# Zero-padded key operands read from scratch memory in causal attention, in one block with a routed feed-forward

**Profile.** The page is one execution under the profiler, slowest core; times in us unless marked ns, Lnnn a source line. Parts: engine busy times, 40 slices in busy tenths (PEclk is TensorE's granted clock), DMA queues, the critical chain, the costliest instruction groups (busy, mean ns, idle before and its releaser), DMA issues. The chain is left out here.

```text
span 770.6 us, 15723 instructions
## 1 busy us (share of the span) xinstructions
PE 612.9 (80%) x4488; PEld 444.1 (58%) x4489; DVE 573.2 (74%) x1283; ACT 426.2 (55%) x765; POOL 404.0 (52%) x592
## 2 busy tenths in 40 slices
PE   3778899999999999999965444048999999999910
PEld 2444555555555555555554433037888888888810
DVE  5967888888888888888517997984666666666687
ACT  2653677777777777777821233124555555555532
POOL 5120455555555555555627544356666666666435
PEclk9985999999999999999987555578999999999965
DMA  5010122222222222222278910001111111111165
GB/s 144 0 26 21 46 67 66 69 69 63 62 69 69 69 69 69 69 68 71 60 196 220 329 57 30 0 0 42 49 46 46 44 44 46 46 45 46 34 180 158
DMA packets 50886, 55.94 MB, mean 73 GB/s; under 512 B 7456, under 2 KB 32544, under 8 KB 50848
## 3 DMA queue, kind: packets, MB, share of 16 engines
q1 hardware_dynamic: 45168, 44.91, 20.6%
q0 software_dynamic: 4672, 9.45, 4.5%
q10 hardware_dynamic: 1008, 1.11, 0.6%
HBM read 25.04 MB, written 17.56 MB: 55 GB/s over the span
## 5 line engine op out<-in xcount | busy, mean ns | idle before, releaser
L450 DVE TENSOR_REDUCE b_row_max<-b_max_ps 128x1 f32<-128x512 f32 (+2 forms) x384 | 175.1, 508 | 48.9 <-PE b_max_ps L486 43.6
L642 POOL TENSOR_SCALAR_AFFINE_SELECT b_probs<-b_probs 128x256 f32<-128x256 f32 (+1 forms) x320 | 109.2, 369 | 160.3 <-ACT b_probs L596 160.0
L596 ACT ACTIVATE b_probs<-b_ab_ps 128x1024 f32<-128x1024 f32 x128 | 128.8, 1020 | 27.4 <-PE b_ab_ps L509 27.3
L484 PE MATMUL b_max_ps<-k_bf,q_own 128*128 (+4 forms) x512 | 127.6, 315 | 9.6 <-DVE b_above L457 4.3
L484 PEld LDWEIGHTS b_max_ps<-k_bf,q_own 128*128 128x128 bf16 x512 | 50.4, 98 | 91.3 <-DVE b_row_max L450 52.2
L1220 POOL DMA_INDIRECT y_rows<-d_y,dst x72 | 70.9, 985 | 55.5 <-DVE d_y L1387 55.5
L486 PE MATMUL b_max_ps<-b_above,b_ident_bf 128*128 128x128 bf16 x512 | 97.2, 226 | 0.0
L509 PE MATMUL b_ab_ps<-q_pack,b_k_own 128*128 128x512 f32 (+2 forms) x384 | 92.8, 350 | 1.0 <-POOL b_k_own L636 0.4
L1373 DVE TENSOR_TENSOR d_g<-d_silu,d_ps 128x512 f32<-128x512 f32 x72 | 49.5, 688 | 53.7 <-ACT d_silu L1321 36.9
L531 PE MATMUL b_o_ps<-b_probs,v_aug 128*32 128x512 f32 (+3 forms) x1024 | 87.6, 441 | 2.4 <-POOL b_probs L642 2.4
L1214 POOL DMA_INDIRECT d_h<-h_rows,src x72 | 69.7, 969 | 31.7 <-issue 21.5
(11 more groups left out here) (200 smaller groups left out, 1255.9 us busy)
## 6 DMA issues: line engine op xcount, KB each, us to landing
sums<-out_T SPq DMA_DIRECT2D x32, 256.0 KB, 2.0
k_pack<-k_hi SPq DMA_DIRECT2D x64, 64.0 KB, 2.0
q_pack<-q_hi SPq DMA_DIRECT2D x64, 64.0 KB
w_lo<-in_w_T SPq DMA_DIRECT2D x4, 1024.0 KB, 8.9
d_y_both<-y_rows SPq DMA_DIRECT2D x8, 512.0 KB, 7.2
a_x<-in_x SPq DMA_DIRECT2D x4, 512.0 KB, 8.2
k_pack<-k_lo SPq DMA_DIRECT2D x32, 64.0 KB, 1.9
q_pack<-q_lo SPq DMA_DIRECT2D x32, 64.0 KB
```

The costliest lines, as they stand in the source:

```text
L450: last = nc.vector.reduce_max(row_max[:, par, i, j:j + 1], bank[:, c:c + 128 * (i + 1)], AX.X)
L484: nc.tensor.matmul(bank[:, c:c + 128 * (i + 1)], q_own[:, gv, j, i * 128:(i + 1) * 128], k_bf[:, bass.ds(bv * L, 128 * (i + 1))], start=Tr ...
L596: nc.scalar.activation(probs[:, par, pair, 1024 * j:1024 * (j + 1)], ab_ps[:, 1024 * j:1024 * (j + 1)], ACT.Exp, scale=scale).then_inc(exp ...
L642: nc.gpsimd.affine_select(out=p, in_=p, pattern=pattern, compare_op=ALU.is_ge, fill=0.0, base=0, channel_multiplier=-1).then_inc(masked, 1)
```

**Timings so far.**

| | before |
|---|---|
| median of 3 runs | 771.47 us (767.74 to 774.65) |
| the profiled execution | 772.35 us, its span 770.6 us |
| TensorE matmul busy | 612.9 us (80%) |
| TensorE weight load busy | 444.1 us (58%) |
| VectorE busy | 573.2 us (74%) |
| ScalarE busy | 426.2 us (55%) |
| GpSimd busy | 404.0 us (52%) |

**Computes.**

```python
h = _layernorm(x, axis=-1) * (1 + ca) + sa
q, k, v = jnp.split(h @ W_qkv + b_qkv, 3, axis=-1)       # (8, 512, 128) each
q = q.reshape(Bx, Lx, H, DK).transpose(0, 2, 1, 3)       # H, DK = 16, 8; k and v alike
scores = jnp.einsum('bhqd,bhkd->bhqk', q, k) / np.sqrt(DK)
causal = jnp.tril(jnp.ones((Lx, Lx), dtype=bool))
scores = jnp.where(causal[None, None], scores, -jnp.inf)
attn = jax.nn.softmax(scores, axis=-1)
out = jnp.einsum('bhqk,bhkd->bhqd', attn, v)
x = x + ga * (out.transpose(0, 2, 1, 3).reshape(Bx, Lx, Dx) @ W_out + b_out)
```

**Patch.** The first stage now stores the hi and lo parts of queries and keys into two scratch tensors in device memory (q_packs, k_packs), in an order of rows in which one head's three parts lie side by side. For each unit one transfer loads the packed queries (96 rows) and four transfers load the keys of one head each into their own 24 rows of a buffer that is zero elsewhere. Both passes read these operands: the first pass uses rows 0 to 95 in float32r, with the queries as weights, in place of bf16 q_own and k_bf; the second uses 128 rows. The row maxima are written into columns 96 to 99 of a 128-column tile, transposed by a float32r matmul with the identity, and ScalarE writes their negatives straight into rows 96 to 99 of the packed queries. Rows 96 to 127 of the key operand are set once. The masking of queries (VectorE) and of keys (ScalarE, GpSimd), the bf16 copies, and the transfer of the maxima are gone. There are four buffers of queries and keys in place of two.

```diff
@@ -31,6 +31,8 @@
 SA, CA, GA, SB_, CB, GB = range(6)
 BIG = 1e30
 S_ROW = HG * DK
+PARTS = 3
+ROWS = HG * PARTS * DK
...
+
+
+def load_unit(sp, io, keep, g, u):
+
+    q_pack, k_own = keep["q_pack"], keep["k_own"]
+    sp.dma_start(q_pack[0:ROWS, g, :].bitcast(F32), io["q_packs"][bass.ds(u * ROWS, ROWS), :]).then_inc(keep["q_in"][g], 16)
+    for j in range(HG):
+        rows = slice(PARTS * DK * j, PARTS * DK * (j + 1))
+        sp.dma_start(k_own[rows, g, j, :].bitcast(F32),
+                     io["k_packs"][bass.ds(u * ROWS + PARTS * DK * j, PARTS * DK), :]).then_inc(keep["k_in"][g], 16)
+
+
+def store_part(queue, packs, b, part, rows, packed):
+
+    place = packs[G * ROWS * b:G * ROWS * (b + 1), :].rearrange("(h s d) n -> h s d n", s=PARTS, d=DK)
+    queue.dma_start(place[:, part, :, :], rows).then_inc(packed, 16)
...
         def _(pool):
 
-            v_aug = keep["v_aug"]
-            pool.dma_start(keep["head_mask"][:], io["head_mask"]).then_inc(set_in, 16)
-            pool.dma_start(one_rows[:], io["one_rows"]).then_inc(set_in, 16)
-            nc.gpsimd.memset(keep["q_own"][:].bitcast(F32), 0.0)
-            nc.gpsimd.memset(keep["q_pack"][:].bitcast(F32), 0.0)
+            v_aug, k_own, row_max = keep["v_aug"], keep["k_own"], keep["row_max"]
             for part, value in ((slice(0, DK), 0.0), (slice(DK, 2 * DK), 1.0), (slice(2 * DK, 32), 0.0)):
                 nc.gpsimd.memset(v_aug[:, :, :, :, part].rearrange("p a t j d -> p (a t j) d"), value)
-            nc.gpsimd.memset(keep["k_pack"][:], 0.0).then_inc(zeroed, 1)
-            pool.wait_ge(set_in, 32)
+            nc.gpsimd.memset(keep["q_pack"][:].bitcast(F32), 0.0)
+            nc.gpsimd.memset(row_max[:].bitcast(F32), 0.0)
+            nc.gpsimd.memset(k_own[:].bitcast(F32), 0.0).then_inc(zeroed, 1)
             pool.wait_ge(zeroed, 1)
-            nc.gpsimd.tensor_scalar(keep["k_pack"][:].rearrange("p a n -> p (a n)"),
-                                    keep["k_pack"][:].rearrange("p a n -> p (a n)"), one_rows[:], None, ALU.add)
-            with pool.Fori(0, NB) as b:
-                pool.wait_ge(hi_done, b * 2 + 1)
-                nc.gpsimd.tensor_copy(q_bf[:, bass.ds(b * L, L)], q_hi[:, bass.ds(b * L, L)])
+            pool.wait_ge(w_in, 48)
+            for j in range(HG):
+                for g in range(G):
+                    last = nc.gpsimd.tensor_copy(k_own[ROWS:128, g, j, :],
+                                                 ident[ROWS:128, ROWS + j:ROWS + j + 1].broadcast_to([128 - ROWS, L]))
+            last.then_inc(k_own_done, 1)
+            for b in range(NB):
+                cols = slice(b * L, (b + 1) * L)
+                pool.wait_ge(hi_done, 2 * b + 2)
+                store_part(pool, io["k_packs"], b, 0, k_hi[:, cols], k_packed[min(b, 1)])
+                store_part(pool, io["k_packs"], b, 2, k_hi[:, cols], k_packed[min(b, 1)])
+                pool.wait_ge(lo_done, b + 1)
+                store_part(pool, io["k_packs"], b, 1, k_lo[:, cols], k_packed[min(b, 1)])
 
         @block.sync
         def _(sp):
             for i in range(NB // 2):
                 tiles = slice(2 * TB * i, 2 * TB * (i + 1))
                 sp.dma_start(x[:, tiles, :], io["x"][:, tiles, :]).then_inc(x_in[i], 16)
+
+            for b in range(NB):
+                cols = slice(b * L, (b + 1) * L)
+                sp.wait_ge(hi_done, 2 * b + 1)
+                store_part(sp, io["q_packs"], b, 0, q_hi[:, cols], q_packed[min(b, 1)])
+                store_part(sp, io["q_packs"], b, 1, q_hi[:, cols], q_packed[min(b, 1)])
+                sp.wait_ge(lo_done, b + 1)
+                store_part(sp, io["q_packs"], b, 2, q_lo[:, cols], q_packed[min(b, 1)])
+            sp.wait_ge(k_own_done, 1)
+            sp.wait_ge(q_packed[0], 16 * PARTS)
+            sp.wait_ge(k_packed[0], 16 * PARTS)
+            for g in range(G - 1):
+                load_unit(sp, io, keep, g, g)
 
         @block.scalar
         def _(act):
...
                     square_root(b // 2 + 2)
                 if b + 2 < NB:
                     modulate(b + 2)
-                act.wait_ge(hi_done, 2 * b + 2)
-                nc.scalar.activation(k_bf[:, cols], k_hi[:, cols], ACT.Copy)
                 act.wait_ge(v_done, b + 1)
                 nc.scalar.activation(v_all[:, TB * b:TB * (b + 1), :].rearrange("p t c -> p (t c)"), v_ps[par][:],
...
@@ -361,7 +388,7 @@
 
             return b + (g + n) // G, (g + n) % G
 
-        def uses(b, g):
+        def sums_uses(b, g):
 
             return b * 2 + g // 2 + 1
 
@@ -379,32 +406,17 @@
         def _(sp):
             sp.dma_start(above_f[:], io["above"]).then_inc(const_in, 16)
 
-            def load(b, g):
-
-                par, src, cols = g % 2, slice(S_ROW * g, S_ROW * (g + 1)), bass.ds(b * L, L)
-                for slot, piece in ((1, k_hi), (2, k_lo), (3, k_hi)):
-                    sp.dma_start(k_pack[S_ROW * slot:S_ROW * (slot + 1), par, :], piece[src, cols]).then_inc(k_in[par], 16)
-                for slot, piece in ((1, q_hi), (2, q_hi), (3, q_lo)):
-                    sp.dma_start(q_pack[S_ROW * slot:S_ROW * (slot + 1), par, :].bitcast(F32), piece[src, cols])\
...
-                        .then_inc(q_in[par], 16)
-
-            def load_max(g):
-                sp.dma_start(q_pack[0:S_ROW:DK, g % 2, :].bitcast(F32), neg_max[:, g % 2, :]).then_inc(q_in[g % 2], 16)
-
             def send_sums(b, g, u):
                 sp.dma_start(sums[bass.ds(u * 128, 128), :], out_T[:, g % 2, :]).then_inc(sums_out[g % 2], 16)
 
-            load(0, 0)
-            sp.wait_ge(neg_done, 1)
-            load_max(0)
-
             def slot(b, g, u):
-                if ahead(u, 1):
+                if ahead(u, 3):
                     if not first(u, 1):
                         sp.wait_ge(c_done, u * 2)
-                    load(*where(b, g, 1))
-                    sp.wait_ge(neg_done, u + 2)
-                    load_max((g + 1) % G)
+                    if isinstance(u, int) and u == 1:
+                        for packed in (keep["q_packed"][1], keep["k_packed"][1]):
+                            sp.wait_ge(packed, 16 * PARTS * (NB - 1))
+                    load_unit(sp, io, keep, (g + 3) % G, u + 3)
                 if not first(u, 1):
                     sp.wait_ge(o_copied, u)
                     send_sums(*where(b, g, -1), u - 1)
...
-            def own_queries(b, g):
-
-                for j in range(HG):
-                    own_head(b, g, j)
-
-            def own_head(b, g, j):
-                rows = slice(S_ROW * g, S_ROW * (g + 1))
-                nc.vector.tensor_scalar(q_own[rows, g, j, :], q_bf[rows, bass.ds(b * L, L)],
-                                        head_mask[rows, j:j + 1], None, ALU.mult).then_inc(q_own_done, 1)
-
-            def maxima(v, par, next_own=None):
+            def maxima(v, par):
 
 
                 for f, parts in enumerate(FILLS):
-                    if next_own and f in OWN_AT:
-                        own_head(*next_own, OWN_AT.index(f))
                     dve.wait_ge(fill_done, v * NF + f + 1)
                     bank = max_ps[bank_of_fill(v, par, f)]
                     if len(parts) == 2 and parts[1][1] == 1:
-                        last = nc.vector.reduce_max(row_max[:, par, 1, parts[0][0]:parts[0][0] + 2],
+                        last = nc.vector.reduce_max(row_max[:, par, 1, ROWS + parts[0][0]:ROWS + parts[0][0] + 2],
                                                     bank[:].rearrange("p (j n) -> p j n", j=2), AX.X)
                     else:
                         for j, i, c in parts:
-                            last = nc.vector.reduce_max(row_max[:, par, i, j:j + 1],
+                            last = nc.vector.reduce_max(row_max[:, par, i, ROWS + j:ROWS + j + 1],
                                                         bank[:, c:c + 128 * (i + 1)], AX.X)
                     last.then_inc(red_done, 1)
 
             nc.vector.tensor_copy(ident_bf[:], ident[:]).then_inc(const_cast, 1)
-            own_queries(0, 0)
+            nc.vector.tensor_copy(ident_r[:], ident[:]).then_inc(const_cast, 1)
             dve.wait_ge(const_in, 16)
             nc.vector.tensor_copy(above[:], above_f[:]).then_inc(const_cast, 1)
-            maxima(0, 0, (0, 1))
-            maxima(1, 1, (0, 2))
+            maxima(0, 0)
+            maxima(1, 1)
 
             def slot(b, g, u):
                 if ahead(u, 2):
                     dve.wait_ge(max_T_done, u + 1)
-                    maxima(u + 2, g % 2, where(b, g, 3) if ahead(u, 3) else None)
+                    maxima(u + 2, g % 2)
 
             batches(dve, slot)
...
@@ -469,20 +469,21 @@
 
         @block.tensor
         def _(pe):
-            pe.wait_ge(const_cast, 2)
+            pe.wait_ge(const_cast, 3)
 
             def fill(bv, gv, v, f):
 
                 if f == 0:
-                    pe.wait_ge(q_own_done, v * HG + HG)
+                    pe.wait_ge(q_in[gv], bv * 16 + 16)
```

(100 more changed lines are left out.)

**Effect.** Slower: a run takes 6.9% more time than it did.

The changed kernel takes 825.79 us, the median of 4 runs (825.11 to 826.06). The kernel before takes 773.06 us beside it (767.74 to 775.2). The ratio is 1.0692, with a 95% interval of 1.0633 to 1.075: the kernel is slower by about 53 us.

| us | before | after | difference |
|---|---|---|---|
| start of the first fill of the first pass | 52.29 | 72.58 | +20.3 |
| from there to the last copy of sums, 32 units of attention | 337.9 | 370.7 | +32.7 |
| from there to the end | 380.4 | 380.2 | -0.2 |
| span | 770.6 | 823.4 | +52.8 |

The account below looks back on a forecast made before the run. TensorE together with VectorE was taken to set a unit's 10 us. Loads of 1.9 us less 1.5 us of waits gave +0.4 us a unit, about +13 us; 771.5 + 13 + 5 (start) = 789 us, range 766 to 808.

Parts of the forecast that it names:

- the wait: In attention units, most of TensorE's 1.5 us wait for row maxima can go with VectorE's 1.7 us of query masks.
- The late start: First attention unit: its loads queue behind the projection stage's stores, put at +5 us.
- the weight loads: First pass, 16 matmuls a unit: float32r loads 190 ns against 96, whole difference counted, 1.5 us a unit.
- the transposes: Transposed maxima in each unit: four loads go from 4 columns to 128, 83 to 190 ns, 0.4 us.
- the right sign: Whole kernel: predicted slower, with chance 0.68 of over 1% slower, 0.14 within 1%, 0.18 over 1% faster.
- 38 us of stores hide under a projection stage of 36 us: Projection stage, about 36 us: stores 12.6 MB, 38 us at 329 GB/s; the first unit's loads queue behind.
- the first fill had needed no transfer before: Start of attention: before the change, the first fills needed no transfer; part of the +5 us start term.

**Why the forecast was right in direction and too low in size.**

The forecast was 789 us, within 766 to 808; the kernel takes 825.8 us, against 773.1 us before.

**The main cause.** Two costs make up the loss of 53 us. The larger is the type of the first pass's operands: its products for the maxima read float32r where they read bf16. With bf16 views of the same operands alone, the changed kernel took 793.3 us, 32.5 us less, and a unit of attention 10.00 us in place of 10.93. The smaller is the start: the first matmul of attention came at 72.6 us in place of 52.3 us, because SyncE had still to hand over stores and loads before it could leave the first stage. With the stores of six of eight batches moved behind that point it came at 55.8 us, and the kernel took 808.4 us, 17.4 us less. Both edits together gave 776.6 us, 1.0035 of the kernel before (1.0006 to 1.0063).

**The step that failed most** is the wait: the forecast let 1.5 us of TensorE's waiting in a unit go with the masks on VectorE, and taking them off returned 0.2 us. Over its 30 units that is some 39 us. The late start was put at 5 us and cost 20, 15 us more. Two other terms were too high, by 0.6 us a unit for the weight loads and 0.3 us for the transposes, together some 27 us over 30 units, and hid much of this. That the forecast missed by 37 us and had the right sign owes something to luck.

**Right in kind, too high in size: float32r loads are exposed.** The forecast counted the difference of the two kinds of weight load, 190 against 96 ns, for all 16 products of a unit, because the matmul in front of each is only the 128-column mask: 1.5 us a unit. The loads measured 197 ns, and the type cost 0.93 us of a unit's wall time. The mechanism was right and the term was high by 0.6 us, since not all loads are exposed and most of them not in full. In one unit of the changed kernel's timeline (fills from 209.88 to 219.65 us) the six groups of products take 0.99 us more than with bf16 views (205.75 to 214.61 us). Three of the 16 products stand right behind a product of the second pass and lose nothing: their float32r columns stream in the time of bf16 ones (0.40 us for 512 columns in both). The other 13 lose about 0.08 us each. So it is the load that costs, not the streaming. The Trainium skill, TensorE: Matmul & The Clock Gate, section Weight-path perf modes, says that Fast Weight Load is on when the number of weights is 128 and the type is not FP32, and that it measured about a factor of two; it does not speak of float32r. The trace agrees if float32r counts as FP32 there: 197 ns against 98 ns for the same tile, the second read as every other bf16 element. No run here shows that this mode is the cause.

**Wrong: taking the masks off VectorE frees TensorE's wait.** The forecast set 1.5 us a unit of waiting for the maxima against 1.7 us of masks on VectorE and took the wait as gone. In the changed kernel that wait is still 1.4 us a unit. In the kernel before, without the masks for 28 of 32 units, a unit fell by only 0.20 us (9.95 to 9.75) and the time by 7.4 us, where the forecast's reasoning asked for 35 to 45. TensorE's wait was 14.6 us in 100 us with the masks and without, and VectorE's own wait for TensorE went from 12.8 to 29.6 us. The wait is not VectorE's amount of work. The code and the timeline fit a round between two engines over two score banks: TensorE may fill a bank only when the reduction two fills back is done, and VectorE may reduce only when the fill is done, so each stands for the other in turn. The changed kernel's timeline shows both sides of one round:

```profile
210.50 1.35 DVE L450 TENSOR_REDUCE row_max<-b_max_ps 128x1 fp32r<-128x512 f32 x3 [0.63 <-PE b_max_ps L487]
...
211.67 0.19 PEld L485 LDWEIGHTS b_max_ps<-k_own,q_pack 96*128 96x128 f32 x1 [0.63 <-DVE row_max L450]
...
212.41 0.69 DVE L446 TENSOR_REDUCE row_max<-b_max_ps 128x2 fp32r<-128x512 f32 x1 [0.56 <-PE b_max_ps L487]
```

VectorE stood 0.63 us for the fill, TensorE 0.63 us for the reduction, VectorE 0.56 us for the next fill. The row that should have warned is in the page of the kernel before, where the reductions themselves had stood 43.6 us for TensorE's fills:

```profile
L450 DVE TENSOR_REDUCE b_row_max<-b_max_ps 128x1 f32<-128x512 f32 (+2 forms) x384 | 175.1, 508 | 48.9 <-PE b_max_ps L486 43.6
```

VectorE had time to spare there, and giving it less to do let it wait longer.

**Mis-sized: the wider transposes.** The forecast gave them 0.4 us a unit, by load times. The group of four went from 0.33 us (204.96 to 205.29 us) to 0.44 us (217.73 to 218.17 us), 0.1 us. Everything in a unit other than the operands' type and the query masks cost 10.00 - 9.75 = 0.25 us a unit by difference; of that only the transposes have a row of their own, and the rest stays open.

**Wrong: the late start costs 5 us.** It cost 20.3 us. The forecast let 38 us of stores hide under a projection stage of 36 us and left only the first loads to wait. The 38 us were right: SyncE's stores went out from 22.45 to 60.65 us. What failed is the overlap. The 36 us for eight batches were the busy and idle time of the copies of queries, and that idle time held 7.4 us of waiting ahead of the first one. In the kernel before, the first copy starts at 19.4 us and the last at 47.7 us, 28 us in all. 12.6 MB in 28 us would be 450 GB/s, and the stretch from 24 to 52 us moved 314, so a backlog was bound to form. The second half of the step was missing altogether: the first stage ends for all engines when SyncE is through, and SyncE issued stores until 60.65 us and fifteen loads until 68.0 us. Transfers that no one yet needed stood in front of everyone. A smaller slip: the forecast said that the first fill had needed no transfer before, but in both kernels it waits for the causal constant, and starts 2.9 and 4.1 us after that transfer is issued. The Trainium skill, DMA: Bandwidth & Descriptors, section Specifications, puts the device memory's limit for one core at about 358 GB/s, its share when a stack's 716 GB/s are divided by two cores. Here one core runs. The fastest of the page's 40 slices (20.6 us each) shows 345 GB/s, and no run went higher over such a slice; over 1.75 us the changed kernel reached 369 GB/s. What bounds the stores was not tested.

**What the sum should have been.** Units: +0.93 for the type, -0.20 for the masks, +0.25 for the rest, 0.98 us, times 32 = 31 us; start 20 us; together 51 us against 53 measured. The steady unit misses the first ones: from the first fill to the first copy of sums, mostly with the granted clock at half, it is 38.9 us in the kernel before, 42.3 us in the changed one and 36.0 us in it with bf16 views alone. So 6.3 of the 32.5 us that the bf16 views gave back lie there.

**What to carry to other kernels.**

When two engines hand a few buffers back and forth, look at both sides' waits before counting a lighter engine as a gain: if each waits for the other, the lighter engine's work may not be what sets the pace. What is left to try, and no run here did, is a shorter round or another buffer. Before an operand moves to a four-byte type, price its weight load against the matmul in front of it, in each place that reads it; one pass may need the precision and the other not, and the same tile can be read as bf16 in the second. Transfers that an engine hands over in a stage delayed here the end of that stage for every engine once they came faster than they drained, so put those that nobody needs yet behind the boundary.

**What was not expected of the hardware.**

A float32r tile read as bf16 with a step of two elements, as weights and as the moving operand, ran like a packed bf16 tile. A load took 98 ns, where the kernel before had 96, and the mask's matmul followed a product of 512 columns after 0.24 us, where it was 0.23 us (206.04 to 206.27 us in the kernel before).

Handing a 256 KB store to a busy set of transfers took SyncE long: 0.5 to 0.7 us each at first, about 1.8 us each at the end, with the transfers 97% busy from 24 to 52 us. GpSimd took about 0.53 us each the whole time. Whether storing the queries from GpSimd too would have ended the stage sooner was not tried.

TensorE's granted clock was at half (1.2 GHz) at the start of attention in both kernels. The stretches of the kernel before, then after:

```profile
64.00:72.00 8.00, 6.86 (x31) 3.31 (x32) 7.07 (x16) 2.39 (x3) 0.00 (x0) 0.50 0.20 50
72.00:80.00 8.00, 5.88 (x29) 3.69 (x29) 5.11 (x11) 4.34 (x6) 3.73 (x7) 0.71 0.00 1
```

```profile
88.00:96.00 8.00, 7.82 (x30) 5.91 (x30) 4.94 (x10) 1.15 (x2) 0.00 (x0) 0.50 0.00 0
96.00:104.00 8.00, 7.44 (x31) 5.21 (x30) 4.88 (x10) 2.43 (x4) 1.71 (x5) 0.71 0.01 3
```

The clock began to rise some 20 to 28 us after the first fill before (52.3 us) and 23 to 31 us after it in the changed kernel (72.6 us), though TensorE had stood for 4.3 us in the one and 21.5 us in the other. These two kernels also differ in the operands' type. A pair of the same type says the same: with bf16 views TensorE had stood 21.7 us and the clock began to rise 15 to 23 us after the first fill (72.74 us); with the late stores as well it had stood 3.0 us, and it was 18 to 26 us (53.96 us). The longer idle time changed little of that.
